# Joint phases, row sums and weight halves at other places in a vision layer's kernel

## The chip, the core and the metric

The kernel runs on one core of one Trainium2 chip. The metric is the device time of one execution in microseconds, the median of several runs. A profiled execution gives the trace: which instruction ran when on TensorE (PE, its weight loads PEld), VectorE (DVE), ScalarE (ACT), GpSimd (POOL), and what SyncE (SP) issued.

## The reference, cut to what matters

Two images of 64x64 tokens of 256 values go through windowed attention (8x8 windows, 8 heads, rotary angles), get a class token, then pass a layer with phasor memories and a routed feed-forward. The parts that the change touches:

```python
attn = softmax(q * scale @ k.T)                  # 64 tokens, 8 heads, rotary q and k
key_phasor = exp(1j * tanh(mlp(x)) * PI)         # 16 planes = 4 sets of 4; queries alike
joint_key = prod(kp, axis=2)                     # over the sets: 4 joint phases
joint_query = prod(qp, axis=2)
km = cumsum(joint_key, axis=1)                   # over the tokens
key_memory = concatenate([zeros, km[:, :-1]])    # without the token itself
resonance_mag = abs(key_memory * conj(joint_query)).mean(-1)
surprise = 0.5 * (1 - tanh(scale * (resonance_mag / sqrt(pos) - thr)))
write_gate = sigmoid(surprise_scale * (surprise - 0.5) + surprise_bias)
```

A product of phasors is the phasor of the summed phases, so a joint phase is the sum over four sets, wrapped into one turn; phases are kept in half turns.

## The kernel before, in words

The kernel is a row of blocks: tokenizer, normaliser, encoders, phasors, retrieval, router, feed-forward. Between two blocks all engines meet. Inside a block each engine has its own instruction list and waits on counting semaphores; `after` is a wait that is left out where its value is zero.

The **tokenizer** (L83 to L469) works in 78 pipeline steps over 64 pairs of windows. Steps 0 to 15 are written out, 16 to 55 are a loop of 8 steps a turn, 56 to 77 are written out again. In step s it projects q and k for the newest pair and takes older pairs through later stages: scores 5 steps behind (SCORE), normalising 6, transposes 7, times V 8, output projection 12, its bias 13, statistics 14. VectorE's step (L298) is: row maxima of the scores (L304), subtraction (L307), then for the newest pair the cosine product (L314), a shuffle of neighbouring lanes (L316), the sine product of the shuffled rows (L318), then for the older pair the sum of the exponentials (L323), its reciprocal (L326), and the statistics of a finished tile (L330). ScalarE takes the exponential (L429) between L307 and L323. GpSimd's step (L383) is: probabilities times reciprocal (L389), output bias (L396), the low half of x (L381), cosine plus sine product (L403). From step 64 on nothing new is projected. Behind all steps GpSimd forms the low halves of the encoder weights (L409), of 128x1792 and 128x512: a fp32 weight is kept as a high part (rounded, ScalarE, L451) and a low part (the rest), and each product takes three matmuls.

The **encoders** (L520 to L740) run over units of two tiles of 128 tokens, 32 units and one for the class token, the middle ones in a loop of two units a turn. TensorE runs nearly the whole time. VectorE's unit (L636) is: normalise the next unit (`xn`, L621), low half of its transposes (L628), copy the previous unit's phases into `th` (L633), add V's bias (L649), and in units 1 to 4 some tables (`late`). ScalarE applies tanh to the phases and gelu.

The **phasors** (L754 to L875) turn phases into sines and cosines (`trig`, 56 columns of 65 tiles: 4 joint and 16 other key columns, as many of the query, 16 of a third kind) and derive the write gates. VectorE first forms the joint phases of all tiles (L788 to L798), two gate columns, and the magnitude of all phases (L804); ScalarE takes the sine of all columns (L850) and the cosine as the sine of a shifted magnitude (L852). TensorE sums the joint keys within each tile, over all tokens ahead (`C_STRICT`, 1 where the token is earlier) and over all of them (`C_ONES`). VectorE scans the tile totals (L812), subtracts the tile's own (L815), adds the sums within the tile (L816) and the class token's keys (L820), and multiplies by the joint queries (L824 to L832). ScalarE takes the root and two tanh. The **retrieval** begins with GpSimd's products of `trig` and the gates, written into `kq`, which VectorE has cleared (L806).

Of the kernel before, what the change touches and what calls it, by code (L numbers as in the profile page):

```python
# [15 lines left out]
P = 128  # L16
# [20 lines left out]
C_STRICT = C_TRI + P  # L37
C_ONES = C_STRICT + P
# [44 lines left out]
def tokenizer(nc, g, a):  # L83


    with ExitStack() as ctx:
# [82 lines left out]
        with nc.Block() as block:  # L169
# [127 lines left out]
            def _(dve):  # L297
                def step(s, i):  # L298
# [10 lines left out]
                    if live(s, 0):  # L309
# [68 lines left out]
            def _(pool):  # L378
# [4 lines left out]
                def step(s, i):  # L383
# [15 lines left out]
                    if live(s, 0):  # L399
# [120 lines left out]
def encoders(nc, g, a):  # L520


    with ExitStack() as ctx:
# [12 lines left out]
        ph_t = sb("ph_t", [P, P])  # L536
        b2_ready, ffn_high, late_step = sem("b2_ready"), sem("ffn_b_high"), sem("late_step")
# [25 lines left out]
        with nc.Block() as block:  # L563
            @block.vector
            def _(dve):
# [69 lines left out]

                def unit(u, m):  # L636
# [8 lines left out]
                    if not first(u):  # L645
# [108 lines left out]
def phasors(nc, g):  # L754

    with ExitStack() as ctx:
# [5 lines left out]
        turn = sb("turn", [P, NT, 2, JOINT])  # L762
        part = [sb(f"part{i}", [P, NT, 2, JOINT]) for i in range(2)]
        tot, km = sb("tot", [P, NJ]), sb("km", [P, NJ])

        pr = [x[:, :, :, :].rearrange("p t q j -> p (t q j)")[:, i * NJ // 2:(i + 1) * NJ // 2]
              .rearrange("p (b f t) -> p b f t", b=B, f=JOINT) for x in (turn, part[1]) for i in range(2)]
# [1055 lines left out]
```

## Time and profile before

| what | value |
|---|---|
| median of 3 runs | 1164.72 us (1164.63 to 1168.06) |
| the profiled execution's own time | 1164.46 us |
| its span, first to last instruction | 1162.7 us |
| PE busy | 1005.4 us (86%) |
| DVE busy | 733.9 us (63%) |
| ACT busy | 617.0 us (53%) |
| POOL busy | 435.1 us (37%) |
| mean granted clock of TensorE | 0.934 |

Shares over the whole span say little, as the stages have different limits. Times inside the trace count from the span's start. A timeline row gives start, duration, engine, line and operation, output and input, and in brackets how long the engine had been idle and what ended it. A row by window gives the stretch and its length, then the busy time of PE, PEld, DVE, ACT and POOL with instruction counts, then the granted clock, the busy share of the DMA engines and GB/s. A row by line ends in busy time, mean ns of one, and idle time ahead of it.

### The profile page before, as it was taken

How to read it: one execution, taken by the hardware profiler on the slowest of the kernel's cores; microseconds unless marked ns; L12 is line 12 of the kernel's file. 1: busy time of each engine (PE TensorE's matmuls, PEld its weight loads, DVE VectorE, ACT ScalarE, POOL GpSimd, SP SyncE). 2: the span in 40 equal slices, each digit the busy share in tenths (PEclk: the TensorE clock that was granted, in tenths of full speed). 3: DMA queues.
4: the chain of work that ended last, by engine and by line, in shares of the span. 5: the costliest groups of instructions: out<-in, count | busy, mean ns of one | idle time of the engine just before them, and what ended most of it. 6: DMA issues, size and time to landing. Idle time of an engine off the chain costs nothing. (4 is left out here: it accounts for less than half of the span.)

```text
span 1162.7 us, 30182 instructions
## 1 busy us (share of the span) xinstructions
PE 1005.4 (86%) x10631; PEld 867.6 (75%) x10631; DVE 733.9 (63%) x1916; ACT 617.0 (53%) x1505; POOL 435.1 (37%) x765
## 2 busy tenths in 40 slices
PE   6899999999849999999998299999993119999996
PEld 5677777777639999999997167778772118999995
DVE  6999999999733332222222558888888755556442
ACT  5666666666534545545544434444545606666552
POOL 4777777777551111111110033333550022432321
PEclk9999999999889999999999579999996558999998
DMA  6111001000000000000000001113113510111100
GB/s 194 34 30 29 27 27 30 29 27 7 2 1 1 2 0 0 0 0 0 0 0 1 9 9 47 36 37 128 36 38 133 191 36 28 52 49 37 45 28 18
DMA packets 44071, 40.66 MB, mean 35 GB/s; under 512 B 4932, under 2 KB 41320, under 8 KB 44008
## 3 DMA queue, kind: packets, MB, share of 16 engines
q1 hardware_dynamic: 40936, 31.44, 8.4%
q0 software_dynamic: 3072, 8.39, 2.3%
q8 instruction: 39, 0.64, 0.2%
q14 instruction: 24, 0.20, 0.1%
HBM read 18.84 MB, written 20.98 MB: 34 GB/s over the span
## 5 line engine op out<-in xcount | busy, mean ns | idle before, releaser
L628 DVE TENSOR_TENSOR xn_t<-bank,xn_t 128x512 fp32r<-128x512 f32 (+1 forms) x33 | 22.6, 684 | 197.5 <-ACT xn_t L673 197.5
L687 ACT ACTIVATE hid<-bank,enc_b 128x256 f32<-128x256 f32 (+1 forms) x231 | 109.2, 473 | 58.8 <-PE bank L80 58.8
L78 PE MATMUL bank<-xn_t,enc_w 128*128 128x256 f32 (+1 forms) x462 | 133.0, 288 | 1.5 <-DVE xn_t L628 1.5
L664 POOL TENSOR_TENSOR h<-h,bias_wide 128x512 f32 (+2 forms) x33 | 42.1, 1276 | 235.9 <-DVE xn L621 235.9
L80 PE MATMUL bank<-xn_t,enc_w 128*128 128x256 f32 (+1 forms) x462 | 129.2, 280 | 0.0
L79 PE MATMUL bank<-xn_t,enc_w 128*128 128x256 f32 (+1 forms) x462 | 129.2, 280 | 0.0
L403 POOL TENSOR_TENSOR V<-V 128x512 f32<-128x512 f32 x64 | 82.6, 1291 | 70.9 <-DVE V L318 70.9
L78 PEld LDWEIGHTS bank<-xn_t,enc_w 128*128 128x128 f32 x462 | 87.7, 190 | 7.4 <-issue 5.5
L429 ACT ACTIVATE V<-V 128x512 f32<-128x512 f32 x64 | 40.4, 631 | 89.8 <-DVE V L307 89.8
L80 PEld LDWEIGHTS bank<-xn_t,enc_w 128*128 128x128 f32 x462 | 87.8, 190 | 0.0
L79 PEld LDWEIGHTS bank<-xn_t,enc_w 128*128 128x128 f32 x462 | 87.7, 190 | 0.0
L1443 POOL DMA_INDIRECT out<-f_res,idx x32 | 31.8, 993 | 131.1 <-DVE f_res L1517 126.3
L993 POOL TENSOR_TENSOR kq<-trig,gg 128x40 f32 (+1 forms) x65 | 16.5, 254 | 161.2 <-PE bank L1031 117.3
L440 ACT ACTIVATE V<-bank 64x128 f32<-64x128 f32 x256 | 69.5, 272 | 10.4 <-PE bank L80 3.5
L1508 DVE TENSOR_TENSOR ffn_hid<-f_hid,ffn_hid 128x512 fp32r<-128x512 f32 x64 | 43.6, 691 | 46.3 <-ACT ffn_hid L1568 46.3
L78 PE MATMUL bank<-ffn_hl,ffn_hid 128*128 128x256 f32 x256 | 72.5, 283 | 0.0
L79 PE MATMUL bank<-ffn_hl,ffn_hid 128*128 128x256 f32 x256 | 72.4, 283 | 0.0
L80 PE MATMUL bank<-ffn_hl,ffn_hid 128*128 128x256 f32 x256 | 72.3, 282 | 0.0
L389 POOL TENSOR_TENSOR V<-V,sinv 128x512 f32<-128x512 f32 x64 | 67.0, 1047 | 11.4 <-DVE sinv L326 11.4
L283 PE MATMUL bank<-V 128*128 128x256 f32 x256 | 68.5, 391 | 2.7 <-ACT h L444 1.9
L1053 PE MATMUL bank<-wout,y_t 128*128 128x256 f32 x260 | 68.9, 389 | 1.1 <-DVE h L1146 0.6
L1592 ACT ACTIVATE f_hid<-bank,th 128x512 f32<-128x512 f32 x64 | 44.0, 690 | 47.5 <-PE bank L80 47.2
(330 smaller groups left out, 3143.8 us busy)
## 6 DMA issues: line engine op xcount, KB each, us to landing
V<-in_x_t SPq DMA_DIRECT2D x64, 128.0 KB, 2.2
rows<-h SPq DMA_DIRECT2D x16, 512.0 KB
out<-h SPq DMA_DIRECT2D x16, 512.0 KB
ffn_raw<-in_ffn_w SPq DMA_DIRECT2D x2, 1024.0 KB, 7.3
th<-in_enc_w SPq DMA_DIRECT2D x1, 896.0 KB, 6.2
V<-in_qkv_w SPq DMA_DIRECT2D x3, 256.0 KB, 3.7
f_h<-rows,idx POOLq DMA_INDIRECT x32, 2.8
out<-f_res,idx POOLq DMA_INDIRECT x32, 2.4
```

The source lines that it names most:

```text
L78: nc.tensor.matmul(out, lhs[HI], rhs[HI], start=start, stop=False)
L79: nc.tensor.matmul(out, lhs[HI], rhs[LO], start=False, stop=False)
L80: return nc.tensor.matmul(out, lhs[LO], rhs[HI], start=False, stop=stop)
L283: t = nc.tensor.matmul(ps_proj, o_t[:, turn(m), k, at:at + P], wproj[:, k, :], start=(k == 0), stop=(k == KC - 1))
L389: nc.gpsimd.tensor_tensor(rows, rows, sinv[:, :].unsqueeze(2).to_broadcast([P, HEADS, WTOK]), ALU.mult).then_inc(p_ready, 1)
L403: nc.gpsimd.tensor_tensor(qk_t[:, turn(i), j], rope_c[:, m], rope_s[:, m], ALU.add).then_inc(rope_added, 1)
L440: t = nc.scalar.activation(v_half[c * WTOK:(c + 1) * WTOK, i % VBUF, w, :], ps_v[w * WTOK:(w + 1) * WTOK, c * P:(c + 1) * P], ACT.Copy)
L664: nc.gpsimd.tensor_tensor(rest, rest, wide[:, W_OUT, :].unsqueeze(1).to_broadcast([P, w, DIM]), ALU.add)
L687: nc.scalar.activation(hid[:, c, 0:n], ring[c % RING][:, 0:n], ACT.Gelu, bias=b1[:, c:c + 1]).then_inc(gelu_done, 1)
L1053: x = nc.tensor.matmul(ps_w[:, 0:DIM], y_t[:, m, k, :], wout[:, k, :], start=(k == 0), stop=(k == KC - 1))
L1508: nc.vector.tensor_tensor(hid_hl[:, LO, c, :], hid[:, c % RING, :], high(hid_hl[:, HI, c, :]), ALU.subtract).then_inc(hid_split, 1)
L1592: nc.scalar.activation(hid[:, c % RING, :], ring[c % RING][:, :], ACT.Gelu_apprx_tanh, bias=b1[:, c:c + 1]).then_inc(gelu_done, 1)
```

## The change

It has three parts. In the tokenizer's step VectorE's row sums (L323) stand between the shuffle (L316) and the sine product (L318), with the wait for the exponential ahead of them and the wait for the shuffle behind. GpSimd's low weight halves become six pieces (four of 448 columns of the first weight, two of 256 of the second), one in each of steps 64 to 69, behind that step's other work. The joint phases are formed in the encoders, unit by unit, by four small operations on VectorE behind the copy of V, and for the class token's unit at the end. In the phasors the joint columns' sine and cosine come first, the other columns after them in two pieces each, with their magnitudes in pieces too. TensorE waits for the joint ones alone, and takes the sums with ones first. The other matrix becomes minus one for the token itself and all later ones, so that the inclusive scan plus this gives the sum of the earlier tokens. The class token's keys are added to each image's first tile total ahead of the scan. GpSimd clears `kq`.

```diff
-C_STRICT = C_TRI + P
-C_ONES = C_STRICT + P
+C_REST = C_TRI + P
+C_ONES = C_REST + P
...
                         nc.vector.stream_shuffle(rope_s[:, m], ps_z[m], [lane ^ 1 for lane in range(32)]).then_inc(z_moved, 1)
+                    if live(s, SCORE):
+                        p = s - SCORE
+                        dve.wait_ge(exp_done, p + 1)
+                        nc.vector.tensor_reduce(ssum[:, :], probs[:, (i - SCORE) % 2], AX_X, ALU.add).then_inc(sum_done, 1)
+                    if live(s, 0):
+                        m = i % 2
                         dve.wait_ge(z_moved, s + 1)
                         nc.vector.scalar_tensor_tensor(out=windows(rope_s[:, m]), in0=windows(rope_s[:, m]), scalar=qkb[:, 1, j:j + 1], in1=sin,
                                                        op0=ALU.add, op1=ALU.mult).then_inc(rope_done, 1)
                     if live(s, SCORE):
-                        p, m = s - SCORE, i - SCORE
-                        dve.wait_ge(exp_done, p + 1)
-                        nc.vector.tensor_reduce(ssum[:, :], probs[:, m % 2], AX_X, ALU.add).then_inc(sum_done, 1)
+                        p = s - SCORE
                         dve.wait_ge(sum_done, p + 1)
...
+                    elif isinstance(s, int) and s < LAST + 3 * KC:
+                        low_encoder(s - LAST)
+                def low_encoder(piece):
+
+                    i, k = (0, piece // 2) if piece < 2 * KC else (1, piece - 2 * KC)
+                    half = NHID * P // 2
+                    cols = slice(piece % 2 * half, (piece % 2 + 1) * half) if i == 0 else slice(0, DIM)
+                    pool.wait_ge(enc_high, i + 1)
+                    nc.gpsimd.tensor_tensor(enc_hl[i][:, LO, k, cols], enc_w[i][:, k, cols], high(enc_hl[i][:, HI, k, cols]), ALU.subtract)
...
-                for i in range(len(enc_w)):
-                    pool.wait_ge(enc_high, i + 1)
-                    nc.gpsimd.tensor_tensor(enc_hl[i][:, LO], enc_w[i][:, :, :], high(enc_hl[i][:, HI]), ALU.subtract)
...
+                def joint_phases(u):
+
+                    m = tiles(u)
+                    q = th[:, bass.ds(u * EU * NCOL, m * NCOL)].rearrange("p (i n) -> p i n", n=NCOL)[:, :, 0:COL_L].rearrange("p i (q n) -> p i q n", q=2)
+                    sets = q[:, :, :, JOINT:JOINT + PLANES].rearrange("p i q (s j) -> p i q j s", s=SETS)
+                    dve.wait_ge(ph_copied, u + 1)
+                    nc.vector.tensor_reduce(jsum[:, 0:m], sets, AX_X, ALU.add).then_inc(joint_summed, 1)
+                    dve.wait_ge(joint_summed, u + 1)
+                    nc.vector.tensor_scalar(jturn[:, 0:m], jsum[:, 0:m], 0.5, MAGIC, ALU.mult, ALU.add).then_inc(joint_turned, 1)
+                    dve.wait_ge(joint_turned, u + 1)
+                    nc.vector.tensor_scalar(jturn[:, 0:m], jturn[:, 0:m], MAGIC, -2.0, ALU.subtract, ALU.mult).then_inc(joint_back, 1)
+                    dve.wait_ge(joint_back, u + 1)
+                    nc.vector.tensor_tensor(q[:, :, :, 0:JOINT], jturn[:, 0:m], jsum[:, 0:m], ALU.add)
...
+                    if not first(u):
+                        joint_phases(u - 1)
                     if isinstance(u, int) and u <= LATE:
                         late(u)
                 order(dve, unit)
                 move_phases(UNITS)
+                joint_phases(UNITS)
...
+            @block.gpsimd
+            def _(pool):
+                nc.gpsimd.memset(g["kq"][:, :, :, :], 0.0)
...
+                for c in (COL_K, COL_Q):
+                    n = magnitude(cosine[:, :, c:c + JOINT], angle[:, :, c:c + JOINT])
+                n.then_inc(abs_done, 1)
+                V.memset(mag[:, CLS:NT], 0.0)
                 V.tensor_scalar(gg[:, 0, :], t3[:, :, COL_G], 0.1, 0.1, ALU.mult, ALU.add)
                 done(V.tensor_scalar(gg[:, 1, :], t3[:, :, COL_G], -0.5, 0.5, ALU.mult, ALU.add))
                 V.tensor_scalar(gg[:, 1, :], gg[:, 1, :], sc["posw"], None, ALU.mult)
...
+                for out, x in zip(others(cosine), others(angle)):
+                    magnitude(out, x).then_inc(abs_done, 1)
+
+                dve.wait_ge(trig_ready, 2)
                 dve.wait_ge(sums_ready, 1)
                 half = 2 * JOINT * TPB
+                first = ps_tot[:, :].rearrange("p (b f t) -> p b f t", b=B, t=TPB)[:, :, :, 0]
+                done(V.tensor_tensor(first, first, g["jcls"][:, :].unsqueeze(1).to_broadcast([P, B, 2 * JOINT]), ALU.add))
...
-                done(V.tensor_tensor(tot[:, :], tot[:, :], ps_tot[:, :], ALU.subtract))
+                dve.wait_ge(sums_ready, 2)
                 done(V.tensor_tensor(km[:, :], tot[:, :], ps_pre[:, :], ALU.add))
...
-                act.wait_ge(joint_ready, 1)
-                nc.scalar.activation(trig[:, :, 1, :], t3[:, :, 0:NPH], ACT.Sin, scale=PI_IN)
+                nc.scalar.activation(joint(sine), joint(angle), ACT.Sin, scale=PI_IN)
                 act.wait_ge(abs_done, 1)
-                nc.scalar.activation(trig[:, :, 0, :], trig[:, :, 0, :], ACT.Sin, bias=g["half_pi"][:, :], scale=-PI).then_inc(trig_ready, 1)
+                nc.scalar.activation(joint(cosine), joint(cosine), ACT.Sin, bias=g["half_pi"][:, :], scale=-PI).then_inc(trig_ready, 1)
...
+                for out, x in zip(others(sine), others(angle)):
+                    nc.scalar.activation(out, x, ACT.Sin, scale=PI_IN)
+                for i, x in enumerate(others(cosine)):
+                    act.wait_ge(abs_done, i + 2)
+                    nc.scalar.activation(x, x, ACT.Sin, bias=g["half_pi"][:, :], scale=-PI)
...
-                pe.wait_ge(trig_ready, 2)
+                pe.wait_ge(trig_ready, 1)
...
+                for dst, col in ((ps_tot, C_ONES), (ps_pre, C_REST)):
...
-    c[:, C_STRICT:C_STRICT + P] = p[:, None] < p[None, :]
+    c[:, C_REST:C_REST + P] = -(p[:, None] >= p[None, :]).astype(np.float32)
```

## Rows read from the trace of the kernel before

**Rows 1.** Busy time by window (165 to 190 us), then VectorE's timeline, steady tokenizer steps.

```profile
165.00:190.00 25.00, 24.26 (x444) 18.92 (x427) 24.18 (x49) 17.11 (x53) 19.80 (x22) 1.00 0.11 31
...
175.37 0.67 DVE L304 TENSOR_REDUCE smax<-bank 128x8 f32<-128x512 f32 x1
...
177.35 0.73 DVE L316 STREAM_SHUFFLE V<-bank 128x512 f32<-128x512 f32 x1
178.12 0.75 DVE L318 SCALAR_TENSOR_TENSOR V<-V,qkb,const 128x512 f32<-128x512 f32 x1
178.78 0.68 DVE L323 TENSOR_REDUCE ssum<-V 128x8 f32<-128x512 f32 x1
179.50 0.20 DVE L326 RECIPROCAL sinv<-ssum 128x8 f32<-128x8 f32 x1
...
182.06 0.73 DVE L316 STREAM_SHUFFLE V<-bank 128x512 f32<-128x512 f32 x1
```

**Rows 2.** Timeline of TensorE: an unrolled step and a loop step of the tokenizer.

```profile
57.02 1.03 PE L283 MATMUL bank<-V 128*128 128x256 f32 x4
57.88 0.38 PE L236 MATMUL bank<-const,V 128*128 128x128 f32 x2
...
181.44 1.02 PE L283 MATMUL bank<-V 128*128 128x256 f32 x4
182.58 0.63 PE L236 MATMUL bank<-const,V 128*128 128x128 f32 x4
```

**Rows 3.** Timeline of VectorE and GpSimd in the tokenizer's last steps.

```profile
305.99 0.69 DVE L304 TENSOR_REDUCE smax<-bank 128x8 f32<-128x512 f32 x1 [0.74 <-PE bank L253]
...
308.10 0.69 DVE L323 TENSOR_REDUCE ssum<-V 128x8 f32<-128x512 f32 x1 [0.69 <-ACT V L429]
...
309.11 1.04 POOL L389 TENSOR_TENSOR V<-V,sinv 128x512 f32<-128x512 f32 x1 [2.34 <-DVE sinv L326]
...
310.06 0.69 DVE L304 TENSOR_REDUCE smax<-bank 128x8 f32<-128x512 f32 x1 [0.74 <-PE bank L253]
```

**Rows 4.** Groups by line, GpSimd, 334 to 341 us, and VectorE's next start.

```profile
L409 POOL TENSOR_TENSOR enc_w<-th,enc_w 128x1792 fp32r<-128x1792 f32 x1 | 4.0, 3960 | 0.0
L409 POOL TENSOR_TENSOR enc_wv<-th,enc_wv 128x512 fp32r<-128x512 f32 x1 | 1.3, 1266 | 0.0
...
340.56 0.27 DVE L499 TENSOR_TENSOR mean<-raw 128x65 f32<-128x65 f32 x1 [4.69 <-PEq L169]
```

**Rows 5.** Busy time by window, encoders, and two rows of VectorE's timeline there.

```profile
346.00:630.00 284.00, 283.46 (x2814) 273.82 (x2815) 79.68 (x187) 141.60 (x294) 40.85 (x32) 0.99 0.00 0
...
399.85 0.73 DVE L621 TENSOR_SCALAR xn<-h,mean,rstd 128x256 f32 x2
407.02 0.69 DVE L628 TENSOR_TENSOR xn_t<-bank,xn_t 128x512 fp32r<-128x512 f32 x1 [6.44 <-ACT xn_t L673]
```

**Rows 6.** Timeline of VectorE: end of the encoders, and phasors.

```profile
634.60 0.22 DVE L633 COPY th<-bank 128x57 f32<-128x57 f32 x1 [2.12 <-PE bank L709]
...
638.30 0.77 DVE L796 SCALAR_TENSOR_TENSOR th<-turn,part 128x260 f32<-128x260 f32 x2
...
639.53 3.94 DVE L804 SCALAR_TENSOR_TENSOR trig<-th 128x3640 f32<-128x3640 f32 x1
...
651.00 1.26 DVE L812 TENSOR_TENSOR_SCAN tot<-const,bank 128x256 f32<-128x256 f32 x2 [6.45 <-PE bank L874]
...
654.54 0.59 DVE L824 TENSOR_TENSOR turn<-km,trig 128x256 f32<-128x256 f32 x1
```

**Rows 7.** Timeline of ScalarE in the phasors.

```profile
635.11 1.28 ACT L850 ACT_TABLE_LOAD   x1 [0.93 <-PEq L563]
639.11 3.24 ACT L850 ACTIVATE trig<-th 128x3640 f32<-128x3640 f32 x1 [2.71 <-DVE th L796]
...
658.71 0.42 ACT L859 ACTIVATE turn<-turn 128x256 f32<-128x256 f32 x1 [9.22 <-DVE turn L832]
```

**Rows 8.** Timeline of TensorE in the phasors.

```profile
647.13 3.84 PE L874 MATMUL bank<-trig,const 128*128 128x128 f32 x16 [12.56 <-ACT jcls L854]
```

More of the change, by code:

```diff
@@ L536, in encoders @@
         ph_t = sb("ph_t", [P, P])
+        jsum, jturn = sb("jsum", [P, EU, 2, JOINT]), sb("jturn", [P, EU, 2, JOINT])
+        joint_summed, joint_turned, joint_back = sem("joint_summed"), sem("joint_turned"), sem("joint_back")
         b2_ready, ffn_high, late_step = sem("b2_ready"), sem("ffn_b_high"), sem("late_step")
@@ L761, in phasors @@
         NJ = B * 2 * JOINT * TPB
-        turn = sb("turn", [P, NT, 2, JOINT])
-        part = [sb(f"part{i}", [P, NT, 2, JOINT]) for i in range(2)]
+        NJ = B * 2 * JOINT * TPB
+        prods = sb("prods", [P, 4, NJ // 2])
         tot, km = sb("tot", [P, NJ]), sb("km", [P, NJ])
-        pr = [x[:, :, :, :].rearrange("p t q j -> p (t q j)")[:, i * NJ // 2:(i + 1) * NJ // 2]
-              .rearrange("p (b f t) -> p b f t", b=B, f=JOINT) for x in (turn, part[1]) for i in range(2)]
+        pr = [prods[:, i, :].rearrange("p (b f t) -> p b f t", b=B, f=JOINT) for i in range(4)]
         mag = sb("mag", [P, NT])
-        joint_ready, abs_done, trig_ready = sem("joint_ready"), sem("abs_done"), sem("trig_ready")
+        abs_done, trig_ready = sem("abs_done"), sem("trig_ready")
         step_done, sums_ready, square_ready, root_ready = sem("ph_step_done"), sem("sums_ready"), sem("square_ready"), sem("root_ready")
@@ L772, in phasors @@
         ps_pre, ps_tot = g["bank"][0:2]
+        pair = lambda ap: ap[:, :, 0:COL_L].rearrange("p t (q n) -> p t q n", q=2)
+        joint = lambda ap: pair(ap)[:, :, :, 0:JOINT]
+        others = lambda ap: (ap[:, :, COL_K + JOINT:COL_Q], ap[:, :, COL_Q + JOINT:NPH])
+        angle = t3[:, :, 0:NPH]
+        cosine, sine = trig[:, :, 0, :], trig[:, :, 1, :]
         with nc.Block() as block:
+            @block.gpsimd
+            def _(pool):
+                nc.gpsimd.memset(g["kq"][:, :, :, :], 0.0)
             @block.vector
@@ L783, in done, with magnitude @@
                     dve.wait_ge(step_done, count[0])
-                def sets(c, s):
-                    return t3[:, :, c + JOINT + s * JOINT:c + JOINT + (s + 1) * JOINT]
-                for q, c in enumerate((COL_K, COL_Q)):
-                    V.tensor_tensor(part[0][:, :, q, :], sets(c, 0), sets(c, 1), ALU.add)
-                    V.tensor_tensor(part[1][:, :, q, :], sets(c, 2), sets(c, 3), ALU.add)
-                done(V.memset(mag[:, CLS:NT], 0.0))
-                done(V.tensor_tensor(part[0][:, :, :, :], part[0][:, :, :, :], part[1][:, :, :, :], ALU.add))
-                done(V.tensor_scalar(turn[:, :, :, :], part[0][:, :, :, :], 0.5, MAGIC, ALU.mult, ALU.add))
-                done(V.tensor_scalar(turn[:, :, :, :], turn[:, :, :, :], MAGIC, None, ALU.subtract))
-                for q, c in enumerate((COL_K, COL_Q)):
-                    n = V.scalar_tensor_tensor(out=t3[:, :, c:c + JOINT], in0=turn[:, :, q, :], scalar=-2.0,
-                                               in1=part[0][:, :, q, :], op0=ALU.mult, op1=ALU.add)
-                n.then_inc(joint_ready, 1)
+                def magnitude(out, x):
+                    return V.scalar_tensor_tensor(out=out, in0=x, scalar=-1.0, in1=x, op0=ALU.mult, op1=ALU.max)
+                for c in (COL_K, COL_Q):
+                    n = magnitude(cosine[:, :, c:c + JOINT], angle[:, :, c:c + JOINT])
+                n.then_inc(abs_done, 1)
+                V.memset(mag[:, CLS:NT], 0.0)
                 V.tensor_scalar(gg[:, 0, :], t3[:, :, COL_G], 0.1, 0.1, ALU.mult, ALU.add)
@@ L814, in _ @@
                 done(n)
-                done(V.tensor_tensor(tot[:, :], tot[:, :], ps_tot[:, :], ALU.subtract))
+                dve.wait_ge(sums_ready, 2)
                 done(V.tensor_tensor(km[:, :], tot[:, :], ps_pre[:, :], ALU.add))
                 k5 = km[:, :].rearrange("p (b c f t) -> p b c f t", b=B, c=2, f=JOINT)
-                for b in range(B):
-                    n = V.tensor_tensor(k5[:, b].rearrange("p c f t -> p (c f) t"), k5[:, b].rearrange("p c f t -> p (c f) t"),
-                                        g["jcls"][:, :].unsqueeze(2).to_broadcast([P, 2 * JOINT, TPB]), ALU.add)
-                done(n)
                 jq = [trig[:, 0:NPAIR, c, COL_Q:COL_Q + JOINT].rearrange("p (b t) f -> p b f t", b=B) for c in range(2)]
@@ L866, in _ @@
             def _(pe):
-                pe.wait_ge(trig_ready, 2)
-                for b in range(B):
-                    for c in range(2):
-                        keys = trig[:, b * TPB:(b + 1) * TPB, c, COL_K:COL_K + JOINT].rearrange("p t f -> p f t")
-                        at = (b * 2 + c) * JOINT * TPB
-                        for dst, col in ((ps_pre, C_STRICT), (ps_tot, C_ONES)):
+                pe.wait_ge(trig_ready, 1)
+                for dst, col in ((ps_tot, C_ONES), (ps_pre, C_REST)):
+                    for b in range(B):
+                        for c in range(2):
+                            keys = trig[:, b * TPB:(b + 1) * TPB, c, COL_K:COL_K + JOINT].rearrange("p t f -> p f t")
+                            at = (b * 2 + c) * JOINT * TPB
                             n = nc.tensor.matmul(dst[:, at:at + JOINT * TPB], const[:, col:col + P], keys, start=True, stop=True)
-                n.then_inc(sums_ready, 1)
+                    n.then_inc(sums_ready, 1)
 def retrieval(nc, g, a):
```

4 lines of the change are left out of this document (removed).

## The prediction

> **What bounds the kernel now.** I read the stages first, from the busy time by window, then the timeline of each stage that the change enters. There are four places.
>
> In the tokenizer's steady steps VectorE has no gap between two instructions: 24.18 of 25 us busy. One step runs from shuffle to shuffle in 4.71 us [rows 1], and 40 of the 64 steps are such loop steps. TensorE comes close behind. From the start of the output projection (L283) to the transposes of the next step (L236) it takes 1.14 us in a loop step, and 0.86 us in an unrolled step where nothing held it back [rows 2]. It thus has some 0.28 us of slack a step. The chain of one step through all engines (max, subtract, exp, copies, transposes, scores, next max) takes 4.07 us where it stands alone, in the last steps [rows 3], so it does not bound the loop.
>
> At the tokenizer's end only GpSimd works: it splits the encoder weights in 4.0 + 1.3 us. VectorE begins the next block after 4.69 us without work [rows 4].
>
> The encoders are TensorE's: 283.46 of 284 us busy, VectorE 79.68. VectorE has written `xn` at 400.58 (399.85 + 0.73) and comes to its next subtraction at 407.02 [rows 5]; between the two stand only TensorE's four transposes and ScalarE's copy of them, together some 1.3 us as I estimate them from the copies of 512 columns in these rows (0.7 us each). So `xn` is some 5.1 us early.
>
> The phasors are one serial chain, from the last phases copied at 634.82 to the products at 654.54 and on: the joint phases on VectorE, the sine over all 56 columns (3.24 on ScalarE, with the 3.94 us magnitude on VectorE beside it), the cosine, sixteen recorded matmul passes (3.84), scans and sums [rows 6 to 8].
>
> **Part 1, row sums between shuffle and sine product.** The same instructions in another order. Today two of the pairs are dependent. L318 waits for the shuffle and starts 0.77 us behind its start, though the shuffle lasts 0.73: 0.04 over. L326 waits for the sums and starts 0.72 us behind them, though they last 0.68: again 0.04 over. L323 follows L318 without a wait on it, 0.66 us behind a start whose instruction lasts 0.75: 0.09 under [rows 1]. In the new order (shuffle, sums, sine product, reciprocal) no neighbour depends on the one ahead. The three distances become 0.73 - 0.09, 0.68 - 0.09 and 0.75 - 0.09, sum 1.89 against 0.77 + 0.66 + 0.72 = 2.15. That is 0.26 a step.
>
> The sums wait for the exp. In the last steps they start as soon as it lets them, 2.11 us behind L304 [rows 3]. Their new place is 2.62 us behind L304 (177.35 - 175.37 + 0.64), so the exp is 0.5 us early. Behind that wait are queued the sine product and the rest of the step. GpSimd's addition L403, which waits for the sine product, starts some 0.6 us later in the step; GpSimd is busy 19.80 of 25 us [rows 1], 3.7 of a step's 4.5, and its sum is used a step later. VectorE's 0.26 lies just under TensorE's slack of 0.28, so both would be nearly bound at some 4.45 us. Taken: 0.25 in each of the 40 loop steps, 10.0 us. The 19 unrolled steps with both parts are nearer to TensorE's pace or to the chain's 4.07: a third of it, 0.09 each, 1.7 us. **11.7 us off.** Bounds: nothing, if the distance is no matter of dependence, and 59 x 0.28 = 16.5 us.
>
> A rule speaks against this part. The Trainium skill, page "VectorE: DVE Perf Modes", section "The DRAIN you can't avoid", says that the next instruction waits for the pipe to empty in any case, so a semaphore between two VectorE instructions costs nothing extra. By that rule this part gives 0, and the sum would be 11.7 us smaller. The trace does not agree: 0.04 over with a wait against 0.09 under without one [rows 1].
>
> **Part 2, weight halves in the last steps.** The two operations at the end become six pieces: four of 448 columns, two of 256. By the two rows (3.96 us for 1792, 1.27 for 512) a column costs 2.1 ns and the start 0.19 us: 1.13 us for each of the four, 0.73 for each of the two, 6.0 us altogether against 5.2 [rows 4]. They stand one a step in steps 64 to 69, behind GpSimd's L396. GpSimd waits 2.34 us a step there, for the reciprocal [rows 3], which hides 1.13. In step 64, with the queue still full from the loop, the piece may run on into the next step; the product behind it is transposed two steps after its sums. What ends the block is then VectorE's last statistic: 4.69 us earlier, less the 0.3 that lies between two blocks at the phasors' start (635.11 - 634.82, [rows 6, 7]). **4.4 us off.** If the cover fails, the pieces cost at most their own 6.0 us less the 5.2 that go. Bounds: -0.8 to 6.3 us; the upper end adds 1.9 us, should the encoders' first 20 matmuls find the full clock. I take the middle value, whose cover has a row.
>
> **Part 3, joint phases.** Per unit VectorE gets four small dependent operations. The reciprocal of 128x8 takes 0.20 us [rows 1], and 8 elements is what three of the last unit's have; a 128x260 one takes 0.39 [rows 6]. Four are 0.8 us, at most 1.6. In 32 units they stand behind the copy of V and ahead of the next `xn`, which is 5.1 us early (in the first four units the late tables stand there too, some 3 us): hidden, nothing. TensorE and ScalarE wait for none of them. Without that cover they would cost 0.8 a unit. The last unit's stand open: the block ends at 634.82 + 0.8 = 635.6.
>
> The phasors then go like this. ScalarE's table load starts 0.3 later, at 635.9, and ends at 637.2 (1.28, [rows 7]). It no longer waits for phases: today its first sine starts only at 639.11. An ACTIVATE costs 0.21 us + 0.83 ns an element (from the 256 and the 3640 wide rows, [rows 7]), so 520 elements take 0.64; two give 638.45. VectorE's two 260 wide magnitudes (0.77) are done at 636.7, under the table load. TensorE's first half, now the ones matmuls, ends 1.92 us later at 640.4, the second at 642.3 (3.84 in all, [rows 8], at the low clock as now: 240 ns a pass). VectorE does the gates and the other magnitudes: 1.3 us by today's distance from L796 to L804, and 3.94 x 3120/3640 = 3.4, so it is free at 640.65. It adds the class token's row (0.2 like L633), scans 1.26 and ends at 642.2 [rows 6], then waits for the second sums until 642.35. One addition stands ahead of the products. Today three operations of that kind fill the 2.24 us between scans and products, 0.75 each. So the products start at 643.1, against 654.54 now. Gone from the path are L815 and L820, the long sine and cosine, the long magnitude and the memset, which GpSimd does while it is idle.
>
> The other four sines follow on ScalarE (2 x 3120 x 0.83 ns + 4 x 0.21 = 6.0), the positions' two (1.27) and the root's table (1.28). From 638.5 they end near 647.0. The root is needed 4.17 us behind the products' start [rows 6, 7], at 647.3. Late next is that table, by 0.3 us. **11.4 us off**, bounds 9.5 (joint operations of 0.4 us, one more on ScalarE) to 12.3.
>
> **Sum.** 11.7 + 4.4 + 11.4 = 27.5. The profiled execution took 1164.46 us (span 1162.7, 1.8 around it), 0.3 below the median of 1164.72. So 1137.0 for such an execution, 1137.3 against the median. Router and feed-forward move earlier by the same amount.
>
> **Rivals.**
> 1. *The new order gives nothing*: VectorE's pace is the same, or TensorE takes its place at once. For: TensorE's small slack, and the rule above. Against: rows 1. 1164.7 - 15.8 = 1148.9. Chance 0.10.
> 2. *ScalarE becomes the phasors' bound.* Its sines now read runs of 4, 16 and 32 columns; should they cost half as much again, the root's table is some 3 us late. For: the slack of 0.3. Against: 56 of 57 columns is a strided read too. 1140. Chance 0.07.
> 3. *More is won*: warm first matmuls of the encoders (1.9) and 0.05 more in each loop step (2.0). 1133.4. Chance 0.05.
> 4. *Slower.* The joint phases reach TensorE's path in the encoders: place, `xn` behind them; price, 32 us for each us a unit over the 5.1 of cover. It decides from 6.1 us for four operations, as 0.97 x 32 = 31 us eats the gain and 0.3% more. At 6.4 us a unit the time is 1137.3 + 42 = 1179. For: four waits more, with addresses from loop registers. Against: the rows price the four at 1.6 at most. Chance 0.03.
> 5. *It does not do what it says*, where block starts and waits take back what the parts give: within 0.3%. Chance 0.02.
>
> **How the numbers follow.** The main case has 0.73. Its own range is 1132 to 1143: part 1 from 7 to 14 us, part 3 as bounded, 1 to 2 us for when the clock changes at the stage borders. Towards 1146 the range takes in rival 2 and a weak part 1; rival 1 lies beyond it, with rivals 4 and 5. A difference of 0.3% (3.5 us) is about what a measurement can tell from none. Faster: 0.73 + 0.10 + 0.07 + 0.05 = 0.95, less 0.01 for what I have not named, which goes to same; same 0.03; slower 0.03.
>
> **What would show it.** In the new profile: shuffle, sums, sine product and reciprocal with starts 0.64, 0.59 and 0.66 apart, and steps near 4.45; six pieces of the low weight halves within GpSimd's gaps, and the normaliser 16 us earlier in the span; encoder units as long as now; a first sine of 520 elements right behind its table, and the products 8 us behind the last phases. Steps still at 4.7, a wait of TensorE for `xn`, or a wait of VectorE for the root above 0.6 us would prove a step wrong.

## The result, and the profile after

Beside four runs of the kernel before (median 1165.56 us) the changed kernel took 1137.63 us in the median of four (1134.55 to 1141.27): a ratio of 0.9758, with a 95% interval of 0.9724 to 0.9792. The profiled execution was the longest of the four, 1141.27 us with a span of 1138.8.

**The tokenizer's loop.** Busy time by window, then VectorE's timeline over one step:

```profile
165.00:190.00 25.00, 25.00 (x471) 20.93 (x467) 24.37 (x53) 18.41 (x58) 20.70 (x23) 1.00 0.11 31
...
165.63 0.67 DVE L304 TENSOR_REDUCE smax<-bank 128x8 f32<-128x512 f32 x1
166.34 0.69 DVE L307 TENSOR_TENSOR V<-bank,smax 128x512 f32<-128x512 f32 x1
167.09 0.75 DVE L314 SCALAR_TENSOR_TENSOR V<-bank,qkb,const 128x512 f32<-128x512 f32 x1
...
167.77 0.73 DVE L316 STREAM_SHUFFLE V<-bank 128x512 f32<-128x512 f32 x1
168.40 0.67 DVE L320 TENSOR_REDUCE ssum<-V 128x8 f32<-128x512 f32 x1
168.98 0.74 DVE L324 SCALAR_TENSOR_TENSOR V<-V,qkb,const 128x512 f32<-128x512 f32 x1
169.64 0.20 DVE L330 RECIPROCAL sinv<-ssum 128x8 f32<-128x8 f32 x1
169.75 0.38 DVE L334 BATCH_NORM_STATS2 raw<-h  x1
170.05 0.67 DVE L304 TENSOR_REDUCE smax<-bank 128x8 f32<-128x512 f32 x1
```

One step takes 4.42 us, from L304 to L304, against 4.71 in [rows 1]. Shuffle, sums, sine product and reciprocal start 0.63, 0.58 and 0.66 apart. TensorE is now busy for 25.00 of 25 us (24.26 before). L314, the cosine product, which needs TensorE's new product, starts 0.75 us behind L307; where it has nothing to wait for it starts 0.61 behind it, as in the rows of stats_ahead below. So VectorE now waits some 0.15 us in each step, though no bracket tells it. On TensorE:

```profile
167.61 1.02 PE L283 MATMUL bank<-V 128*128 128x256 f32 x4
168.47 0.60 PE L236 MATMUL bank<-const,V 128*128 128x128 f32 x4
...
172.04 1.03 PE L283 MATMUL bank<-V 128*128 128x256 f32 x4
```

From L283 to L236 are the 0.86 us that [rows 2] had where nothing held TensorE back, no longer 1.14. The bound has changed engine; the run stats_gap below tests this.

**The weight halves**, on GpSimd in the last steps (first and last pieces), and VectorE's first instruction of the next block:

```profile
292.17 1.14 POOL L416 TENSOR_TENSOR enc_w<-th,enc_w 128x448 fp32r<-128x448 f32 x1
293.26 1.04 POOL L393 TENSOR_TENSOR V<-V,sinv 128x512 f32<-128x512 f32 x1
...
306.47 0.73 POOL L416 TENSOR_TENSOR enc_wv<-th,enc_wv 128x256 fp32r<-128x256 f32 x1
308.85 1.04 POOL L393 TENSOR_TENSOR V<-V,sinv 128x512 f32<-128x512 f32 x1 [1.65 <-DVE sinv L330]
...
324.76 0.28 DVE L509 TENSOR_TENSOR mean<-raw 128x65 f32<-128x65 f32 x1 [0.31 <-PEq L169]
```

Behind a 0.73 us piece the normaliser still waits 1.65 us, less than the 2.34 of [rows 3] by about the piece. The 4.69 us without work of [rows 4] have become 0.31.

**The encoders.** The busy time by window again:

```profile
346.00:618.00 272.00, 272.00 (x2698) 262.55 (x2696) 100.19 (x304) 134.14 (x280) 38.26 (x30) 1.00 0.00 0
```

TensorE has no gap here, and VectorE is busy for 37% of the time. Still the stage takes 295.19 us, from the first `xn` to the last phases copied, where it took 291.56: 3.6 us longer. This the prediction did not have.

**The phasors.** VectorE, then ScalarE, then TensorE:

```profile
622.43 0.22 DVE L645 COPY th<-bank 128x57 f32<-128x57 f32 x1 [1.33 <-PE bank L738]
622.69 0.21 DVE L654 TENSOR_REDUCE jsum<-th 128x8 f32<-128x32 f32 x1
...
623.34 0.17 DVE L660 TENSOR_TENSOR th<-jturn,jsum 128x8 f32<-128x8 f32 x1
...
625.04 3.47 DVE L822 SCALAR_TENSOR_TENSOR trig<-th 128x1040 f32<-128x1040 f32 x2
628.60 0.18 DVE L837 TENSOR_TENSOR bank<-bank,jcls 128x16 f32<-128x16 f32 x1
...
630.33 0.69 DVE L843 TENSOR_TENSOR km<-tot,bank 128x512 f32<-128x512 f32 x1 [0.25 <-PE bank L900]
631.05 0.60 DVE L846 TENSOR_TENSOR prods<-km,trig 128x256 f32<-128x256 f32 x1
```

```profile
623.78 1.28 ACT L871 ACT_TABLE_LOAD   x1 [1.76 <-PEq L575]
625.07 0.70 ACT L871 ACTIVATE trig<-th 128x520 f32<-128x520 f32 x1
...
629.44 3.08 ACT L880 ACTIVATE trig<-trig,half_pi 128x1040 f32<-128x1040 f32 x2
...
635.27 0.42 ACT L885 ACTIVATE prods<-prods 128x256 f32<-128x256 f32 x1 [0.34 <-DVE prods L854]
```

```profile
626.44 3.78 PE L900 MATMUL bank<-trig,const 128*128 128x128 f32 x16 [4.04 <-ACT trig L873]
```

The first sine follows its table at once, and the products begin 8.40 us behind the end of the last copy (622.65 to 631.05), where it was 19.72 [rows 6]. The root no longer waits 9.22 us for VectorE as in [rows 7], but 0.34.

### The profile page after: what moved, and what is told of

Its sections match the earlier page's. It is cut to its first block and busy times, and to the rows that moved or that the text cites. A ratio compares the mean times of both kernels' runs of the same rounds, so it can differ in the third digit from the quotient of the medians.

```text
span 1138.8 us, 30342 instructions
## 1 busy us (share of the span) xinstructions
PE 1000.5 (88%) x10631; PEld 876.5 (77%) x10631; DVE 741.6 (65%) x2039; ACT 617.6 (54%) x1509; POOL 436.2 (38%) x770
## 5 line engine op out<-in xcount | busy, mean ns | idle before, releaser
L283 PE MATMUL bank<-V 128*128 128x256 f32 x256 | 68.5, 391 | 2.8 <-ACT h L454 1.9
L1462 POOL DMA_INDIRECT f_h<-rows,idx x32 | 32.5, 1015 | 91.9 <-SPq L1452 76.5
```

Source lines behind the costliest of these rows:

```text
L283: t = nc.tensor.matmul(ps_proj, o_t[:, turn(m), k, at:at + P], wproj[:, k, :], start=(k == 0), stop=(k == KC - 1))
```

## The experiments

Twelve more profiles were taken: eight of other kernels, and four of the two kernels unchanged. The table divides each into the same stages from the first row maximum on, by VectorE's timeline: the steps (first to last row maximum), the tail (last maximum to first `xn`), the encoders (to the last phases copied), the phasors (to the copy of the class token's key, `kcls`), and the rest. Ratios are against the kernel before on the same chip. In the steps, a short fall of TensorE's clock at 65 us adds some 1.5 us; the profiles of after, order_only, joint_only, sines_late, before_third and ahead_all have one, the others do not.

| kernel | median us | ratio (95%) | steps | tail | encoders | phasors | rest |
|---|---|---|---|---|---|---|---|
| before | 1165.56 | | 293.55 | 24.16 | 291.56 | 28.48 | 499.4 |
| changed | 1137.63 | 0.9758 (0.9724-0.9792) | 279.96 | 21.72 | 295.19 | 17.20 | 498.9 |
| order_only | 1152.23 | 0.9889 (0.987-0.9909) | 279.68 | 24.16 | 294.94 | 28.48 | 497.8 |
| weights_only | 1161.02 | 0.9956 (0.994-0.9972) | 292.69 | 19.77 | 295.38 | 28.47 | 497.5 |
| joint_only | 1156.27 | 0.9928 (0.9909-0.9948) | 295.12 | 24.15 | 291.26 | 17.29 | 500.4 |
| after_again | 1136.6 | 0.975 (0.9731-0.9768) | 279.13 | 19.77 | 295.09 | 17.27 | 499.0 |
| stats_ahead | 1150.82 | 0.988 (0.9859-0.9901) | 280.92 | 24.27 | 291.90 | 28.46 | 497.8 |
| stats_gap | 1139.76 | 0.9771 (0.9749-0.9793) | 280.24 | 19.97 | 291.31 | 17.26 | 500.5 |
| joint_twice | 1136.09 | 0.9747 (0.9728-0.9766) | 278.00 | 19.77 | 295.13 | 17.99 | 497.5 |
| before_again | 1166.13 | 0.9995 (0.998-1.001) | 293.58 | 24.15 | 291.31 | 28.48 | 499.2 |
| sines_late | 1143.0 | 0.9814 (0.9774-0.9855) | 279.75 | 19.77 | 293.99 | 23.08 | 498.7 |
| after_third | 1137.61, one run | | 278.08 | 19.77 | 295.11 | 17.27 | 498.9 |
| before_third | 1165.96, one run | | 295.00 | 24.16 | 291.28 | 28.47 | 499.3 |
| ahead_all | 1140.63 | 0.9763 (0.9746-0.978) | 281.84 | 19.88 | 295.03 | 17.26 | 498.9 |

**order_only: part 1 alone.** In the kernel before:

```diff
                         nc.vector.stream_shuffle(...).then_inc(z_moved, 1)
+                    if live(s, SCORE):
+                        dve.wait_ge(exp_done, p + 1)
+                        nc.vector.tensor_reduce(ssum[:, :], probs[:, (i - SCORE) % 2], AX_X, ALU.add).then_inc(sum_done, 1)
                         dve.wait_ge(z_moved, s + 1)
...
-                        nc.vector.tensor_reduce(ssum[:, :], probs[:, m % 2], AX_X, ALU.add).then_inc(sum_done, 1)
```

> The kernel before with part 1 alone (row sums between shuffle and sine product). Theory A (a VectorE instruction starts 0.04 us behind the end of one it waits for and 0.09 us ahead of the end of one it doesn't wait for, and TensorE follows to its own pace of 4.42 us a step): a loop step falls from 4.72 to 4.42 to 4.45 us and the time by 11.7 us (10 to 13.5), ratio 0.990. Rival B (the order gives nothing): ratio 1.000, steps of 4.72. Rival C (TensorE's clock falls more often in the tokenizer because of the denser VectorE): steps of 4.42 but each visit to the low clock costs 1 to 2 us, gain 6 to 9 us. Encoder matmuls: if the joint operations are what makes every unit run at 118 ns a matmul in the profile after the change, here every other unit runs at 113 ns as in the kernel before.

Measured: the steps 13.9 us shorter with a fall of the clock at 65 us among them, in steps of 4.42, while the encoders are 3.4 longer. By the rule of the Trainium skill that the prediction weighed ("VectorE: DVE Perf Modes", "The DRAIN you can't avoid") this kernel would not have been faster; its ratio is 0.9889. The same section also says that an operation that nothing holds back starts earlier, and with this the trace agrees: 0.09 us before the end of the one ahead [rows 1].

**weights_only: part 2 alone.**

```diff
+                    elif isinstance(s, int) and s < LAST + 3 * KC:
+                        low_encoder(s - LAST)
...
-                for i in range(len(enc_w)):
-                    nc.gpsimd.tensor_tensor(enc_hl[i][:, LO], enc_w[i][:, :, :], high(enc_hl[i][:, HI]), ALU.subtract)
```

> The kernel before with part 2 alone (low weight halves in the last steps). Theory A (the pieces are hidden behind GpSimd's waits and VectorE's last statistic ends the block): 4.4 us less, ratio 0.9962; the distance from GpSimd's last bias addition to the first xn falls from 8.9 to 4.5 us. Rival B (the encoders start with a longer stretch at the low clock, or the pieces push the last steps): 2 to 3 us less. Rival C (the first matmuls find the high clock): 6.3 us less.

Measured: the tail 4.39 us shorter (24.16 to 19.77). This kernel too has the longer encoders, without a joint operation in them.

**joint_only: part 3 alone.**

```diff
+                    if not first(u):
+                        joint_phases(u - 1)
...
+                nc.scalar.activation(joint(sine), joint(angle), ACT.Sin, scale=PI_IN)
...
-                nc.scalar.activation(trig[:, :, 1, :], t3[:, :, 0:NPH], ACT.Sin, scale=PI_IN)
```

> The kernel before with part 3 alone (joint phases in the encoders, their sines first). Theory A: the stretch from the last phases' copy to the retrieval's first matmul falls by 11.3 us and the encoders stay as long, so 11.3 us less, ratio 0.9903. Rival B (the joint operations on VectorE change TensorE's rate in the encoders, 118 ns a matmul in every unit in place of every other one): the encoders are 2.8 us longer, so 8.5 us less, ratio 0.9927, and the matmul distances of this run show it while those of the two runs without the joint operations don't. Rival C (the rate is a matter of chance or of which instruction lies where): all four runs of this set show either rate without regard to the joint operations.

Measured: the phasors 11.2 us shorter, and the encoders as short as before. So the joint operations are not what makes the encoders longer. The median fell by less, though, by 0.0072 or some 8.4 us, where 11.3 (0.9903) had been expected with these encoders. Its profile has 1.0 us more in the rest and a fall of the clock at 65 us; the other executions have no profile that would tell of theirs.

**after_again: the changed kernel, unchanged,** for the spread of its stages.

> The changed kernel as it is, for its own profile a second time. Theory A (the profiled execution was a slow one, as TensorE's clock fell three times in its tokenizer and once in that of the kernel before): ratio 0.976, and a profile with another number of falls of the clock, 1.3 to 2 us each. Theory B on the encoders (rate set by the joint operations): every unit at 118 ns a matmul again. If it is chance, this profile shows units at 113 ns.

Measured: 1136.6 us. The tail is now 19.77. The changed kernel's first profile had 21.72 there, with the granted clock at 1.2 GHz from 306 to 312 us, about the start of the tail.

**stats_ahead: another order in the kernel before.**

```diff
-                        nc.vector.reciprocal(sinv[:, :], ssum[:, :]).then_inc(inv_done, 1)
                     if live(s, STAT):
                         nc.vector.bn_stats(raw[:, bass.ds(t * 6, 6)], h[:, bass.ds(t * DIM, DIM)])
+                    if live(s, SCORE):
+                        nc.vector.reciprocal(sinv[:, :], ssum[:, :]).then_inc(inv_done, 1)
```

> The kernel before, with one edit of another kind than the change's: the statistic stands between the row sums and the reciprocal, not behind the reciprocal, so that the reciprocal no longer follows the operation that it needs. Theory A (an operation that needs the one just ahead of it on VectorE starts 0.04 us after its end, one that doesn't starts 0.09 us before it, and VectorE's pace sets the step): one pair of two is parted, so 0.13 us less in each of 40 loop steps and 0.1 in a dozen others, some 5 to 7 us off, 1158 to 1160 us. Rival (the order is worth nothing by itself, and the 13 us of the first two runs come from something else in that edit): no change.

Measured: over twice what was expected. The ratio, 0.988, is about that of part 1 alone, but with the shorter encoders; the steps are 12.6 us shorter, while the whole change takes 15.5 off them where no fall of the clock lies among them (before against after_third). Its VectorE timeline:

```profile
176.34 0.68 DVE L323 TENSOR_REDUCE ssum<-V 128x8 f32<-128x512 f32 x1
176.93 0.42 DVE L327 BATCH_NORM_STATS2 raw<-h  x1
177.27 0.18 DVE L332 RECIPROCAL sinv<-ssum 128x8 f32<-128x8 f32 x1
177.37 0.64 DVE L304 TENSOR_REDUCE smax<-bank 128x8 f32<-128x512 f32 x1
178.04 0.69 DVE L307 TENSOR_TENSOR V<-bank,smax 128x512 f32<-128x512 f32 x1
178.65 0.74 DVE L314 SCALAR_TENSOR_TENSOR V<-bank,qkb,const 128x512 f32<-128x512 f32 x1
```

From the sums to the next maximum it is 1.03 us; in the kernel before it is 1.30 (178.78 in [rows 1], then 180.08 in the rows below). That is 0.27 for one parted pair, not 0.13.

```profile
179.74 0.43 DVE L330 BATCH_NORM_STATS2 raw<-h  x1
180.08 0.67 DVE L304 TENSOR_REDUCE smax<-bank 128x8 f32<-128x512 f32 x1
```

The other half is the instruction behind the waiting one. The statistic does not need the reciprocal, but starts 0.04 us after its end (179.50 + 0.20). Its address comes from a loop register, and VectorE's queue works that out in an operation of its own. One line of the source in one step, the kernel before and then the changed one (columns: engine and operation, count, duration in ns, start of first and last):

```profile
L330 DVEq FUSED_REGOPS  x1: 93/93/93, 179.6 to 179.6; - x1
L330 DVE BATCH_NORM_STATS2 raw<-h x1: 427/427/427, 179.7 to 179.7; - x1
```

```profile
L334 DVEq FUSED_REGOPS  x1: 93/93/93, 169.2 to 169.2; - x1
L334 DVE BATCH_NORM_STATS2 raw<-h x1: 376/376/376, 169.8 to 169.8; - x1
```

Before, the register operation could start only when the queue was through the reciprocal's wait for the sums, at 179.6, and its 93 ns stood on the path. After, it is done 0.5 us ahead. No run took the register away, but the kernel before has the same two instructions in its written-out steps, where the address is a constant and the trace has no register operation:

```profile
282.64 0.68 DVE L323 TENSOR_REDUCE ssum<-V 128x8 f32<-128x512 f32 x1
283.35 0.20 DVE L326 RECIPROCAL sinv<-ssum 128x8 f32<-128x8 f32 x1
283.47 0.37 DVE L330 BATCH_NORM_STATS2 raw<-h 128x6 f32<-128x256 f32 x1
283.76 0.67 DVE L304 TENSOR_REDUCE smax<-bank 128x8 f32<-128x512 f32 x1
```

There the statistic starts 0.12 us behind the reciprocal, not 0.24, from the sums to the next maximum it is 1.12 us, not 1.30, and a step takes 4.55 us, not 4.71. This bears the reading out.

**stats_gap: the statistic in the next dependent pair of the changed kernel,** between the maximum and the subtraction.

```diff
                         nc.vector.tensor_reduce(top, scores, AX_X, ALU.max).then_inc(max_done, 1)
+                        nc.vector.bn_stats(raw[:, bass.ds(t * 6, 6)], h[:, bass.ds(t * DIM, DIM)])
                         dve.wait_ge(max_done, p + 1)
```

> The changed kernel, with the statistic moved between the row maximum and the subtraction, the next dependent pair. Theory A (the step is now TensorE's, 4.42 us long, of which its own matmuls leave no room): VectorE waits 0.1 us longer for TensorE's last product in each step and the time stays within 1.5 us of the changed kernel's. Rival B (VectorE still sets the pace): 0.11 to 0.13 us off each of 40 steps, 4 to 5 us faster. Rival C (the loop of one step's scores, which now holds the statistic as well, has become the bound): up to 0.2 us more in each step, 2 to 8 us slower.

Measured: loop steps of 4.42 us again, and all 40 take 177.3 us, against 176.9 in the changed kernel. Making VectorE quicker brings nothing more (against rival B), and little is lost in the steps either: TensorE, busy 25.00 us of 25 from 165 to 190 us, sets the loop. VectorE's maxima by line, 92 to 255 us:

```profile
L308 DVE TENSOR_REDUCE smax<-bank 128x8 f32<-128x512 f32 x37 | 25.6, 692 | 5.5 <-PE bank L253 1.9
```

VectorE is idle for 5.5 us ahead of 37 maxima, of which the profile puts 1.9 down to TensorE's scores. The median, 1139.76, is 3.2 us above after_again's 1136.6 on another chip, more than the 1.5 expected; by the ratios, 0.9771 and 0.975, whose intervals overlap, this is not told from none.

**joint_twice: the four joint operations twice in every unit.**

```diff
+                    nc.vector.tensor_reduce(jsum2[:, 0:m], sets, AX_X, ALU.add).then_inc(again[0], 1)
...
+                    nc.vector.tensor_tensor(jtry[:, 0:m], jturn2[:, 0:m], jsum2[:, 0:m], ALU.add)
```

> The changed kernel, with the four joint operations of every encoder unit done twice, the second time into tiles that nothing reads. Theory A (VectorE waits longer than they take in every unit, so they cost nothing until the last): 0.8 us more, behind the last unit alone, 1137 to 1138.5 us. Rival (they reach TensorE's path in every unit): 0.84 us for each of 33 units, up to 27 us more; or, if they are what made the encoders 3.5 us longer in the changed kernel, another 3.5 us.

Measured: encoders of 295.13 us as with one set, phasors 0.72 longer. VectorE's wait in a unit, the doubled set behind it:

```profile
405.33 0.69 DVE L642 TENSOR_TENSOR xn_t<-bank,xn_t 128x512 fp32r<-128x512 f32 x1 [4.67 <-ACT xn_t L711]
...
408.42 0.18 DVE L669 TENSOR_TENSOR jtry<-jturn,jsum 128x16 f32<-128x16 f32 x1
409.13 0.74 DVE L635 TENSOR_SCALAR xn<-h,mean,rstd 128x256 f32 x2 [0.54 <-issue]
...
414.12 0.69 DVE L642 TENSOR_TENSOR xn_t<-bank,xn_t 128x512 fp32r<-128x512 f32 x1 [4.25 <-ACT xn_t L711]
```

Even twice the work leaves 4.25 us of the 6.44 in [rows 5]. The cover held.

**sines_late: the changed kernel with the joint sine and cosine behind the four long ones** (the sine's lines are shown).

```diff
-                nc.scalar.activation(joint(sine), joint(angle), ACT.Sin, scale=PI_IN)
...
                 for i, x in enumerate(others(cosine)):
                     act.wait_ge(abs_done, i + 2)
                     nc.scalar.activation(x, x, ACT.Sin, bias=g["half_pi"][:, :], scale=-PI)
+                nc.scalar.activation(joint(sine), joint(angle), ACT.Sin, scale=PI_IN)
```

> The changed kernel, with ScalarE's joint sine and cosine put back behind the four large ones; the wrap stays in the encoders. Theory A (the row sums on TensorE start when the joint cosine is there, and their second half ends last before the products): the joint cosine comes 3.0 + 3.1 us later, the phasors' stage grows from 17.2 to about 23 us, and the kernel takes 5.5 to 6.2 us more; the other half of part 3's gain, some 5 us, then belongs to the wrap that has left the stage. Rival (VectorE, which has its own magnitudes to make, sets the stage either way): under 2 us more.

Measured: 1143.0 us, and phasors of 23.08 us, 5.8 more.

```profile
629.14 3.84 PE L900 MATMUL bank<-trig,const 128*128 128x128 f32 x16 [9.91 <-ACT trig L878]
```

TensorE waits 9.91 us for the joint cosine instead of 4.04. So of part 3's 11.2 us, 5.8 belong to the order of the sines, and the other 5.4 to the rest. No run parts these; by the rows most of it is the wrap that has left the stage: from the last copy's end to the joint phases it was 4.25 us (634.82 to 638.30 + 0.77 [rows 6]) and is 0.86 (622.65 to 623.51), 3.4 less.

**before_again, after_third and before_third: both kernels unchanged,** for their encoders.

> The kernel before, unchanged, for one more profile of its encoders. In the profile of before and in the one with the joint phases alone, 42 large products of every other unit had 113 ns from start to start and those between them 118; in the other profiles nearly all had 118, and the encoders took 3.5 us longer. If that belongs to the program, this profile shows 113 and 118 in turns again and encoders of 291.5 us; if it falls by chance, it may show 118 in all and 295 us.

> The changed kernel, unchanged, for a third profile of its encoders. If the distance of the large products belongs to the program, all units show 118 ns and the encoders take 295 us once more; if it falls by chance, the even or the odd units may show 113 ns and 291.5 us.

> The kernel before, unchanged, for a third profile of its encoders: 113 and 118 ns in turns and 291.5 us if that belongs to the program, perhaps 118 ns in all and 295 us if it falls by chance.

Measured: 291.3 to 291.6 us three times for the kernel before and 295.1 or 295.2 three times for the changed one. This does not fall by chance from run to run. TensorE's transposes of the phases, one in each of 33 units, tell the pace (third profile of before, third of after):

```profile
L709 PE MATMUL bank<-const,ph_t x33: 272/273/328, 364.0 to 635.5; 128*128 128x128 f32 x33
```

```profile
L738 PE MATMUL bank<-const,ph_t x33: 272/273/327, 344.1 to 618.8; 128*128 128x128 f32 x33
```

The 32 distances take 271.5 us in the one and 274.7 in the other. The same row gives 271.5 in joint_only, stats_ahead and stats_gap, and 274.6 or 274.7 in order_only, weights_only, joint_twice, sines_late and ahead_all. There is nothing between the two values. (The rest of the stages' difference lies ahead of the first of these transposes, and goes with the clock: it rises to 2.4 GHz 7.7 us behind the first `xn` in before and 8.7 in after_third, and the stretch takes 19.4 and 19.9 us. In sines_late it rises after 6.2 us, and its stage is 1.1 us shorter than its relatives'.)

**ahead_all: the changed kernel with the order of stats_ahead in place of its own,** tried as a version that might keep the shorter encoders.

```diff
-                        nc.vector.tensor_reduce(ssum[:, :], probs[:, (i - SCORE) % 2], AX_X, ALU.add).then_inc(sum_done, 1)
                         nc.vector.scalar_tensor_tensor(out=windows(rope_s[:, m]), ...).then_inc(rope_done, 1)
+                        nc.vector.tensor_reduce(ssum[:, :], probs[:, m % 2], AX_X, ALU.add).then_inc(sum_done, 1)
...
-                        nc.vector.reciprocal(sinv[:, :], ssum[:, :]).then_inc(inv_done, 1)
                         nc.vector.bn_stats(raw[:, bass.ds(t * 6, 6)], h[:, bass.ds(t * DIM, DIM)])
+                        nc.vector.reciprocal(sinv[:, :], ssum[:, :]).then_inc(inv_done, 1)
```

> The changed kernel with the other order instead of its own: shuffle, sine product and row sums as before, and only the statistic set between the row sums and the reciprocal. Theory A (either order brings VectorE's pace under TensorE's 4.42 us a step): loop steps of 4.42 us again, and the same time as the changed kernel but for what the encoders do: 1136.5 us where they take 295 us, 1133 us if they take 291.5 us as they did with this order in the kernel before. Rival (the changed kernel's order is worth more than the other once the rest is changed too): over 2 us slower.

Measured: 4.42 us a step, and encoders of 295.03 us: the order is not what decides their pace. The 40 loop steps take 178.4 us, though, 1.5 more than the changed kernel's 176.9, which the two steps at each turn of the loop lose (4.6 us each). No run beat the changed kernel by more than can be told.

## Why the prediction came out, and which of its steps did not

The predicted time was 1137.3 us. The time fell where the likeliest case had it, but two of its terms were off: part 1 gave more than the 7 to 14 us that this case allowed, and the encoders took back 3.6 us that it had at nothing. That the two nearly cancelled, so that the number came within 0.4 us, is luck. In spans, the third profile of after (1135.5) stands against the first of before (1162.7), neither with a fall of the clock in its first steps: start +0.8, steps -15.5, tail -4.4, encoders +3.6, phasors -11.2, rest -0.4.

**Part 1 was under-sized: 15.5 us, not 11.7.** The unrolled steps gave 2.0 (predicted 1.7): 1.0 in the eleven before the loop and 1.0 in the last eight. The loop gave 13.4, against 10.0. So the step that failed is the term of 0.25 us a step. Two things were missed. VectorE's own gain is not 0.26 us but some 0.44 a step: 0.29 by which the step became shorter, and 0.15 in which VectorE now waits. The prediction summed three distances (1.89 us, measured 1.87) and left out what stands behind them: from reciprocal to statistic another 0.13 lay (0.24 to 0.11, the register operation), and from the statistic on 0.04. And TensorE's slack was taken as the last 0.25 to be had, while it gave 0.29, and some 1.5 us in addition. By VectorE's timeline of before 40 steps took 190.3 us, not 40 x 4.72 = 188.8, as it paid some 0.35 us at a turn of the loop; after, they take 176.9, which is 40 x 4.42. What the prediction had right is which engine is next. With the changed kernel's order and with that of stats_gap VectorE has time left, and both stop at TensorE's 4.42; the order of stats_ahead and ahead_all gives VectorE 0.27 instead, which just reaches the same 4.42 within a turn but still loses some at the turns (178.4 us for the 40 steps).

**Part 2 was right:** 4.39 us in weights_only, and the same tail in four of the changed kernel's relatives, against 4.4 predicted. The cover named, GpSimd's wait for the reciprocal, shrank by the pieces and was never used up in the steps where it stood alone.

**Part 3 was right in sum and order:** 11.2 us against 11.4, products 8.40 us behind the last phases against 8.28, the root's table ready 0.34 us before it is needed against 0.3, and the joint operations open only in the last unit, 0.9 us there (622.65 to 623.51) against 0.8.

**"Encoder units as long as now" was wrong:** +3.6 us. It was the one stage costed at nothing, by an argument about VectorE alone, which joint_twice and joint_only bear out: the joint operations do cost nothing. What changed, for 3.1 of the 3.6 us, is the pace of TensorE's own products, the same instructions in the same order; the other 0.5 lies in the first unit, where the clock rose 1.0 us later behind the first `xn`. The pace goes with the built program and repeats to 0.1 us. None of the three parts decides it: order_only and weights_only have the slow pace, joint_only the fast one, and stats_gap, which holds all three parts, has the fast one too. The cause stays open.

The rivals: the first (no gain from the order) fell with order_only; the second (ScalarE bound) with the root's wait of 0.34; the slower one with joint_twice; the fifth, no difference, with the ratio of 0.9758. The third, more won, did happen in the loop by more than its 0.05 a step, but its warm start of the encoders did not: the clock is at 1.2 GHz from 323 to 333 us in the third profile of after, across its first `xn` at 324.23.

## What to carry to other kernels

Where an engine has no gap and the next one is 6% behind, look at the starts of its neighbours, not at their durations: a waiting operation costs its own late start and also what its queue has to work out for the instruction behind it, so put a long independent operation between the two. Then ask which engine is next, since every further gain on the first is lost. And compare two kernels stage by stage, also in stages that the change does not enter: here one of them took back 3.6 of the 31 us that the others gave.

## What the runs showed of the hardware

- **Two paces of the same matmuls.** In the encoders, at a granted clock of 1.00, the 42 products with the first weight in a unit are on average 116 ns apart in every other unit and 120 in those between, or 120 in all but the last (most single distances are 113 or 118 ns, as the expectations have it). Which of the two holds depends on the program. Which half of the units is the quick one does not: in the third profile of the kernel before it is the other half than in its first. TensorE is busy without a gap either way, so a profile's page shows it nowhere: only counts of equal rows over equal time do. The rest behind the phasors differs too, whether for the same reason or not, from 497.5 to 500.5 us between kernels that have the same code there, and by 0.2 at most between three profiles of one.
- **What a short fall of the clock costs.** In the first steps the granted clock falls for 3 us in some executions:

```profile
60.00:66.00 6.00, 3.65 (x52) 2.83 (x50) 5.90 (x16) 2.60 (x9) 3.24 (x4) 1.00 0.12 35
66.00:70.00 4.00, 4.00 (x71) 3.27 (x49) 2.73 (x5) 2.59 (x11) 3.30 (x4) 0.59 0.02 4
```

```profile
69.39 0.75 DVE L314 SCALAR_TENSOR_TENSOR V<-bank,qkb,const 128x512 f32<-128x512 f32 x1 [1.24 <-PE bank L80]
```

  These are the changed kernel's windows (a granted clock of 0.59 over 4 us) and, on VectorE's timeline, the wait behind them. From the first maximum to the 60th that kernel takes 260.9 us without such a fall, 262.0 with one at 33 us and 263.7 with this one as well. The kernel before takes 276.4 us with the one at 33 us as without it, and 277.8 with the one at 65. So the fall at 33 us cost the changed kernel 1.1 us and the kernel before nothing, while the one at 65 us cost either of them 1.4 to 1.7. Such a cost is near the half-width of the intervals above (0.002 of 1165 us), so the stages must be compared with the falls marked.
